# A graph network's edge sort: comparisons read their own keys from PSUM, and a piece boundary lies three columns lower

## What was changed

A slab's own keys are copied once to PSUM bank 3, and its comparisons read them there; the keys behind are read from SBUF as before. The third piece loses three columns to the fourth (58, 68, 64 and 18). The last group's `need` counts one unit more if there are extra chunks (nodes with over 289 edges).

```diff
@@ -86,8 +86,7 @@
 for reach in (10, 11, 12):
-    PIECES.append(-(-(E * GW * reach // N + (0 if reach == 12 else 256)) // P) - KEPT * SLW - sum(PIECES))
-PIECES[2] += 1
+    PIECES.append(-(-(E * GW * reach // N + (-256 if reach == 12 else 256)) // P) - KEPT * SLW - sum(PIECES))
@@ -2078,10 +2077,15 @@
+            def own_keys(n):
+                return ps[:, 3, P + n % 2 * SLW:P + (n % 2 + 1) * SLW]
+
             def halo(n):
                 dve.wait_ge(S("halo_given"), n + 1)
                 nc.vector.tensor_copy(keyx[:, n, SLW:KEYS], ps[:, n % 2, 0:HALO]).then_inc(S("halo_kept"), 1)
+                nc.vector.tensor_copy(own_keys(n), keyx[:, n, 0:SLW]).then_inc(S("own_kept"), 1)
                 dve.wait_ge(S("halo_kept"), n + 1)
+                dve.wait_ge(S("own_kept"), n + 1)
@@ -2093,9 +2097,8 @@
                     wait(dve, S("same_used"), done - 3)
-                    own = keyx[:, n, 0:SLW]
                     behind = keyx[:, n, SHIFTS * r + 1:SHIFTS * r + 1 + SLW]
-                    nc.vector.tensor_tensor(eq[done % 4], own.unsqueeze(1).to_broadcast([P, SHIFTS, SLW]),
+                    nc.vector.tensor_tensor(eq[done % 4], own_keys(n).unsqueeze(1).to_broadcast([P, SHIFTS, SLW]),
@@ -2171,8 +2174,10 @@
-                step(nc.vector.tensor_scalar(marks_f[:, 3:4], marks_f[:, 2:3], float(GW * (GROUPS - 1)),
-                                             float(len(UNITS) - 1), ALU.is_ge, ALU.add))
+                step(nc.vector.tensor_scalar(marks_f[:, 3:4], marks_f[:, 2:3], float(GW * (GROUPS - 1)), None, ALU.is_ge))
+                step(nc.vector.scalar_tensor_tensor(marks_f[:, 3:4], extra_to[0:1, SL - 1:SL], 0.0, marks_f[:, 3:4],
+                                                    ALU.is_gt, ALU.max))
+                step(nc.vector.tensor_scalar(marks_f[:, 3:4], marks_f[:, 3:4], float(len(UNITS) - 1), None, ALU.add))
```

## The computation

```python
def _L0_gnn_ref(x, lin_w, lin_b, weight, w_ih, w_hh, b_ih, b_hh, edge_index):
    h = x @ lin_w.T + lin_b
    src, dst = (edge_index[0], edge_index[1])
    for i in range(weight.shape[0]):
        m = h @ weight[i]
        agg = jax.ops.segment_sum(m[src], dst, num_segments=n_nodes)
        h = gru_cell(agg, h, w_ih, w_hh, b_ih, b_hh)
    return h
```

## Baseline

| | |
|---|---|
| median of 3 runs | 6179.75 us |
| the profiled execution's own time | 6159.81 us |
| its span | 6158.0 us |
| comparisons (VectorE, 128x1248, L2098) | 192, 272.4 us busy, 1445 to 1532 ns each, from 28.8 to 856 us |
| scatters (GpSimd, L1344) | 832, median 967 ns, longest 2232 ns, from 85.2 to 1552.6 us |
| VectorE copy from PSUM, 128x288 f32 (L2083) | 0.46 us |
| TensorE matmul L1700, 128x104 bf16 | 11 matmuls in 350 to 380 us, 250 in 590 to 620 us |
| the last comparisons, 830 to 855 us | one every 1.7 us |
| loads of the table issued by 1584 us | 14 of the first pass's 169 |

### Its profile

The page is one execution under the profiler, slowest core; times in us unless marked ns, Lnnn a source line. Parts: engine busy times, 40 slices in busy tenths (PEclk is TensorE's granted clock), DMA queues, the critical chain, the costliest instruction groups (busy, mean ns, idle before and its releaser), DMA issues. The chain is left out here.

```text
span 6158.0 us, 86422 instructions
## 1 busy us (share of the span) xinstructions
PE 4321.5 (70%) x26506; PEld 3591.8 (58%) x26507; DVE 3124.0 (51%) x7555; ACT 2169.3 (35%) x3132; POOL 1774.3 (29%) x1768
## 2 busy tenths in 40 slices
PE   5514481111799899899698997999956666665667
PEld 3303251000577678787586785899945656655655
DVE  6314374000699788787776347788842222222223
ACT  0000020000466555554455555788831111111112
POOL 4774504777000000000000000000025656565651
PEclk7657695555899999999898997999977777777878
DMA  9600001000799388387287880455411111111111
GB/s 363 247 0 0 0 2 31 14 14 16 261 369 353 110 292 285 106 297 233 98 300 209 284 284 6 132 149 148 144 48 38 40 38 39 39 40 36 40 38 33
DMA packets 300423, 796.88 MB, mean 129 GB/s; under 512 B 82770, under 2 KB 106384, under 8 KB 300170
## 3 DMA queue, kind: packets, MB, share of 16 engines
q1 hardware_dynamic: 187594, 558.06, 27.7%
q10 hardware_dynamic: 57120, 177.22, 7.6%
q0 software_dynamic: 55456, 58.46, 4.0%
HBM read 608.90 MB, written 184.68 MB: 129 GB/s over the span
## 5 line engine op out<-in xcount | busy, mean ns | idle before, releaser
L860 POOL DMA_INDIRECT big<-table,idx_ring x880 | 877.8, 997 | 3608.8 <-ACT idx_ring L869 3341.8
L1344 POOL DMA_INDIRECT adj_t<-cell_val,cell_at x832 | 861.4, 1035 | 395.4 <-issue 338.4
L729 PE MATMUL ps<-tiles_r,stage_r 128*128 128x512 f32 x2028 | 805.7, 397 | 32.0 <-ACT tiles_r L688 27.1
L953 DVE TENSOR_TENSOR acc<-ps,acc 128x128 f32 x880 | 256.2, 291 | 1117.5 <-PE ps L911 559.3
L616 DVE TENSOR_SCALAR_CACHE_REDUCE big<-ps 128x512 f16<-128x512 f16 (+2 forms) x724 | 430.2, 652 | 599.3 <-remote 547.8
L924 PE MATMUL ps<-big,ident 128*128 128x128 f32 x1760 | 424.8, 330 | 245.3 <-ACT stage L875 152.5
L1700 PE MATMUL ps<-big,ident_h 128*128 128x104 bf16 (+1 forms) x2880 | 363.9, 262 | 294.5 <-issue 292.1
L924 PEld LDWEIGHTS ps<-big,ident 128*128 128x128 f32 x1760 | 334.8, 237 | 274.7 <-issue 160.6
L1700 PEld LDWEIGHTS ps<-big,ident_h 128*128 128x128 bf16 x2880 | 234.5, 106 | 425.4 <-issue 359.4
L736 PE MATMUL ps<-stage,big 128*128 128x130 f32 x4046 | 465.5, 277 | 16.6 <-DVE big L815 14.2
L736 PEld LDWEIGHTS ps<-stage,big 128*128 128x128 f32 x4046 | 461.3, 193 | 17.2 <-issue 13.4
(11 more groups left out here) (415 smaller groups left out, 8195.8 us busy)
## 6 DMA issues: line engine op xcount, KB each, us to landing
onehot<-adj_t SPq DMA_DIRECT2D x332, 512.0 KB
big<-adj_t SPq DMA_DIRECT2D x332, 512.0 KB
onehot<-adj_s SPq DMA_DIRECT2D x170, 512.0 KB
adj_t<-rows ACTq DMA_DIRECT2D x13, 6656.0 KB
adj_s<-big ACTq DMA_DIRECT2D x157, 512.0 KB
big<-adj_s SPq DMA_DIRECT2D x84, 512.0 KB
x_fm<-adj_s SPq DMA_DIRECT2D x84, 512.0 KB
big<-table,idx_ring POOLq DMA_INDIRECT x880
```

The source lines that it names most:

```text
L729: nc.tensor.matmul(psum_fm(p, n)[:, 0:cut], upper_rows[:, k, :], tile[:, 0:cut], start=k == 0, stop=False, skip_group_check=True)
L860: nc.gpsimd.indirect_dma_start(row_ring[slot][:, u, :], None, table[0:N, :], bass.IndirectOffsetOnAxis(idx_ring[:, slot * CH + u:slot * CH ...
L1344: nc.gpsimd.indirect_dma_start(out, bass.IndirectOffsetOnAxis(cells[:, c:c + 1], 0), cell_val[:, c:c + 1], None).then_inc(S(name), 16)
```

## A guess before measuring

Until 856 us the sort, not GpSimd's 832 scatters, was taken to set the pace. From 6180 us, less 22 for faster scatters, plus 3 for copies and small operations, came about 6160 us, range 6122 to 6192 us.

## On the chip

New time over old: 1.0095, so slower.

The changed kernel is slower: 6239.99 us median (6217.13 to 6271.27, 10 runs) against 6184.08 us (6162.03 to 6197.22, 10 runs), ratio 1.0095, 95% interval 1.0069 to 1.0121. The profiled execution has a span of 6232.4 us, 74.4 us more than that of before. First the page of the changed kernel: busy time by engine, then tenths of busy time in 40 slices, here of 156 us.

What follows compares the result with a forecast made beforehand.

Steps and rivals of the forecast that it cites:

- Each microsecond that GpSimd gains should bring the sort's end forward: Scatters of slabs 0, 2 and 3, where TensorE's slow stretches end: some 26 us at most, perhaps 22 real.
- The strongest other way: In the sort, TensorE's slow stretch catches one more slab, about 42 us per comparison: about 6240 us; slower by over 0.5%: 0.09.
- the comparison's own time: Comparisons in the sort should stay at 1.46 us, since VectorE already reads PSUM at the pace of SBUF.
- the scatters would no longer be held: Scatters beside comparisons: most of the rise from median 0.97 to 1.51 us should go with one operand in PSUM.
- the copies and the boundary: Eight own-key copies at about 0.3 us each, plus two small operations of 0.3 us, cost 3 us; piece boundary gives nothing.

## Review

### Why the prediction was wrong

- **Main cause.** The old comparisons, with both inputs in SBUF, lengthened the scatters beside them from 0.97 to about 1.5 us, and TensorE kept working beside scatters that were held up so: 139 matmuls in 30 us. With the own keys in PSUM the scatters run without a hold, and TensorE falls to 11 matmuls in 30 us in slabs 1, 2, 3 and 4. VectorE waits for it at about 42 us a comparison until each slab's scatters are done. Slabs 1 to 5 took 744 us instead of 656, the last scatter began 89 us later, and the median went from 6184.08 to 6239.99 us (ratio 1.0095, 1.0069 to 1.0121). With only the comparisons' own operand put back in SBUF, and all else of the change kept, the ratio was 1.0021 (0.9982 to 1.0060) and the comparisons ended near 846 us. So the operand's place is shown as the cause. That it acts through the holds rests on less, on the runs with breaks and with an extra read told below.

- **"Each microsecond that GpSimd gains should bring the sort's end forward": this step failed.** It stood in the sum as -22 us; in the profiled executions the sort ended 90 us later (comparisons to 947 instead of 856 us). I saw that the slow stretches end with the scatters and took their starts as fixed. They aren't. The gain in the scatters came, 132 to 135 us for a slab instead of up to 145, some 30 us over four slabs where 26 were forecast, but a stretch that had come in slabs 3 and 5 came in slabs 1 to 4. The trace of the kernel before had the warning: in the 30 us from 140 us on it ran scatters and 139 matmuls side by side, in the very place where scatters were being held up. I read the 1.51 us as pure loss. And what ended near 230 us was no stretch of 11 matmuls, as I had read it: TensorE did 86 in the 30 us from 170 us on, and then nothing for 40 us.

- **The strongest other way was near what came, its number by luck.** I named 6240 us, if other timing let the slow stretch catch one more slab for a step or two, and gave slower 0.09. It caught three more (1, 2 and 4), each for most of its scatters, and spared slab 5. Before, it had lasted through most of two slabs' scatters in slab 3 (247 us, now 179), so that the net is 88 us. What let it in was the operand's new place, and no chance of timing. The range ended at 6192 us, and the median lies 48 us above it.

- **Right: the comparison's own time.** 1.448 us median with PSUM, 1.457 us without. Reading PSUM by itself did not slow TensorE either: with all scatters kept back until the sort was done, every slab from 1 on took 50 to 51 us with the same reads.

- **Right: the scatters would no longer be held.** 0.96 us beside a comparison instead of 1.51. The Trainium skill ("SBUF — State Buffer", section "Who interferes with whom") says that a VectorE instruction with two SBUF inputs contends with a GpSimd instruction that reads SBUF, and that one with at most one SBUF input, outside the 2-port perf modes, doesn't. With that rule the traces agree: an extra operation of 0.80 us stretched a scatter to 1.31 us with both inputs in SBUF, and left it at 0.97 us with one in PSUM. What the rule leaves out is that the held scatter was worth something.

- **Not shown apart: the copies and the boundary.** A copy took 0.26 us and eight cost 2 us. By 1643 us only 12 loads of the table had been issued, so the group that the moved boundary serves, 143 loads in, was far off. The run with the own operand put back keeps both; its interval leaves them at most 0.6% together.

- **What breaks and holds do.** Two memsets on GpSimd, 0.5 us, after every third scatter brought the ratio to 1.0023 (0.9996 to 1.0049), with the comparisons still on PSUM. So breaks between the scatters help without the old operand. The mean pace is not all of it: the scatters of a slab took 145 us with these breaks and 141 to 145 us with the old holds, in slabs 0, 1 and 3, but in the second 30 us of slab 1's scatters TensorE did 48 matmuls with breaks and 193 with holds. An extra VectorE read of SBUF behind each comparison, of full size, gave 94 to 133 matmuls in 30 us over much of two slabs and failed in two; one of half size failed in four. How large a hold is needed, and what tips a slab, stays open. So does why scatters slow TensorE's issue at all: the profile gives "issue" as its wait, that is, nothing it can see (456.9 us of it before these matmuls, 292.1 before the change). Whether TensorE's supply of instructions is behind it was not tested.

### What to carry to other kernels

Before a collision between two engines is removed, look at a third one: here TensorE kept its pace longer while VectorE held up the scatters, and making a slab's scatters up to 7% faster cost 1% of the time. Where an engine's pace beside another's work has two levels (11 and 139 matmuls in 30 us), don't forecast from where the slow level ends; ask what starts it, and how long after the other engine's start. And see what follows an overlapped stage: a sort that ended 490 us sooner was worth nothing, as the scatters it had hidden came bare behind it.

### What the runs showed of the hardware

- Indirect scatters back to back (1.27 us each, 25 in 30 us) can bring TensorE down to one matmul in 2.8 us, with the granted clock at 0.50, which is the lower of its two levels. DMA traffic isn't the cause: in the changed kernel it did 10 in 30 us with the DMA engines busy (share 0.99, from 170 us) and 11 with them 98% idle (from 320 us). Nor is the clock: at 0.50 it did 94 beside held scatters (full-size extra read, from 470 us), and at 0.61, a mix of both levels, 136 to 139.
- The fall comes with a delay: in the first 30 us of a slab's scatters TensorE did 92 matmuls in the changed kernel (from 271 us) and 242 in the one before (from 578 us), against 254 without scatters (scatters kept back, from 380 us).
- Breaks of about 0.5 us after every third scatter let it do 177 to 187 in the first 30 us and 20 to 23 in the fourth, in slabs 1 to 3.
- A VectorE operation with both inputs in SBUF can lengthen a scatter that it meets by about 0.54 us (1.51 against 0.97), less than its own 1.46 us, and is itself hardly slowed (1.457 against 1.448 us).
